# Layer 2 experts: tokens sorted once by pair of experts, both experts and the last norm in one tile

## The diff under test

A token is sorted once, by its pair of experts (28 pairs), into a table with one region for each pair. The gate builds one-hot arrays of 28 instead of 8 columns and scatters one row of 131 values for each token. While the attention phase runs, the first-layer weights of both experts of every pair are copied beside each other in memory. The new expert phase is unrolled over 91 tiles of 128 rows: it multiplies with both experts, adds both results and the row itself, normalises, and scatters finished rows into the output. The second-layer weights of all experts are loaded once and stay on chip; ScalarE copies the two of a tile into place. The variance's root comes from a bit trick and Newton steps on VectorE for eight tiles at a time, and GpSimd applies the norm. The combining phase is gone. A program-made list of whole tiles comes first and of partly filled ones after, and GpSimd clears the rows behind each region's end.

```diff
+PAIRS = [(a, b) for a in range(E1) for b in range(a + 1, E1)]
+NPAIR = len(PAIRS)
+LISTS = 2 * NPAIR
+ROWP = C + 3
...
+PAIR_BLOCKS = NT + 1
+SPARE_BLOCK = NPAIR * PAIR_BLOCKS
+PAIR_TILES = (NT * P + NPAIR * (P - 1)) // P
+FULL_TILES = -(-(NT * P - NPAIR * (P - 1)) // P)
...
+            if isinstance(it, int) and it == 1 and s < E1 - 1:
+                n, at0 = E1 - 1 - s, E1 * s + s + 1
+                sp.dma_start(w1_pairs[at0:at0 + n, :, 0, :], w1_of[s:s + 1].to_broadcast([n, P, F1])).then_inc(sem["c_w1_pairs"], 16)
+                sp.dma_start(w1_pairs[at0:at0 + n, :, 1, :], w1_of[s + 1:E1]).then_inc(sem["c_w1_pairs"], 16)
...
+        for a in range(E1 - 1):
+            n, at0 = E1 - 1 - a, FIRST_PAIR[a]
+            nc.gpsimd.iota(pair_code[:, :, at0:at0 + n], [[0, TPS], [-1, n]], base=(E1 - a) * E1 + E1 - a - 1,
+                           channel_multiplier=0, allow_small_or_imprecise_dtypes=True)
+            for k in range(2):
+                nc.gpsimd.iota(address[:, NPAIR * k + at0:NPAIR * k + at0 + n], [[PAIR_BLOCKS * 64 + 1, n]],
+                               base=at0 * PAIR_BLOCKS * 64 + a * E1 + a + 1, channel_multiplier=0,
+                               allow_small_or_imprecise_dtypes=True)
+        nc.gpsimd.memset(address[:, LISTS:LISTS + 1], float(SPARE_BLOCK * 64 + 1))
+        for k in range(2):
+            nc.gpsimd.iota(tile_at[:, k:k + 1], [[0, 1]], base=k, channel_multiplier=63 * k + 1,
+                           allow_small_or_imprecise_dtypes=True)
+        nc.gpsimd.iota(pair_row[:, :, :], [[0, TPS], [PAIR_BLOCKS * P, NPAIR]], base=0, channel_multiplier=0,
+                       allow_small_or_imprecise_dtypes=True).then_inc(sem["c_pair_codes"], 1)
...
-                for k in range(2):
-                    for u in range(TPS):
-                        pool.indirect_dma_start(dram["xs1"], bass.IndirectOffsetOnAxis(place[q][:, k, u:u + 1], 0),
-                                                x3[q][:, u, :], None).then_inc(sem[f"c_scatter_out{q}"], 16)
+                for u in range(TPS):
+                    pool.indirect_dma_start(dram["paired"], bass.IndirectOffsetOnAxis(place[q][:, u:u + 1], 0),
+                                            x3[q][:, u, :], None).then_inc(sem[f"c_scatter_out{q}"], 16)
...
-                nc.vector.tensor_tensor(hot2[:, :, :], rev[:, :, :], spread(who[:, 1, :]), ALU.is_equal).then_inc(sem["c_hot2"], 1)
-                dve.wait_ge(sem["c_hot2"], b - 1)
+                nc.vector.tensor_tensor(upper[:, :], who[:, 0, :], who[:, 1, :], ALU.max).then_inc(sem["c_pair"], 1)
+                nc.vector.tensor_tensor(lower[:, :], who[:, 0, :], who[:, 1, :], ALU.min).then_inc(sem["c_pair"], 1)
+                dve.wait_ge(sem["c_pair"], 2 * (b - 1))
+                nc.vector.scalar_tensor_tensor(code[:, :], upper[:, :], float(E1), lower[:, :], ALU.mult, ALU.add)\
+                    .then_inc(sem["c_code"], 1)
+                nc.vector.tensor_tensor(low_first[:, :], who[:, 0, :], who[:, 1, :], ALU.is_gt).then_inc(sem["c_order"], 1)
+                dve.wait_ge(sem["c_code"], b - 1)
                 wait(dve, sem["c_rank_ps"], b - 2)
-                nc.vector.tensor_tensor(hot[:, :, :], hot1[:, :, :], hot2[:, :, :], ALU.add).then_inc(sem["c_hot"], 1)
+                nc.vector.tensor_tensor(hot[:, :, :], pair_code[:, :, :],
+                                        code[:, :].rearrange("p (t a) -> p t a", a=1).to_broadcast([P, TPS, NPAIR]),
+                                        ALU.is_equal).then_inc(sem["c_hot"], 1)
+                dve.wait_ge(sem["c_order"], b - 1)
+                nc.vector.tensor_tensor(held[:, :], low_first[:, :], top[:, 0, :], ALU.mult).then_inc(sem["c_held"], 1)
+                nc.vector.scalar_tensor_tensor(high_first[:, :], low_first[:, :], 0.0, top[:, 0, :], ALU.is_equal, ALU.mult)\
+                    .then_inc(sem["c_held"], 1)
+                dve.wait_ge(sem["c_held"], 2 * (b - 1))
+                nc.vector.tensor_tensor(share[:, 0, :], held[:, :], top[:, 1, :], ALU.max)
+                nc.vector.tensor_tensor(share[:, 1, :], high_first[:, :], top[:, 1, :], ALU.max).then_inc(sem["c_share"], 1)
             if gate3:
                 bb, q = b - 2, par
                 dve.wait_ge(sem["c_rank_ps"], bb + 1)
-                nc.vector.tensor_tensor(at[:, :, :], p_g[:, 64:64 + TPS * E1].rearrange("p (t e) -> p t e", t=TPS),
-                                        base[:, :, :], ALU.add).then_inc(sem["c_at"], 1)
+                nc.vector.tensor_tensor(at[:, :, :], p_g[:, 64:64 + TPS * NPAIR].rearrange("p (t e) -> p t e", t=TPS),
+                                        pair_row[:, :, :], ALU.add).then_inc(sem["c_at"], 1)
                 nc.vector.tensor_reduce(batch_n[:, :], hot[:, :, :].rearrange("p t e -> p e t"), AX, ALU.add)\
                     .then_inc(sem["c_batch_n"], 1)
                 nc.vector.scalar_tensor_tensor(total[:, 0, :], top[:, 0, :], 1e-6, top[:, 1, :], ALU.add, ALU.add)\
                     .then_inc(sem["c_total"], 1)
                 dve.wait_ge(sem["c_at"], bb + 1)
-                nc.vector.tensor_tensor(at1[:, :, :], at[:, :, :], hot1[:, :, :], ALU.mult).then_inc(sem["c_at1"], 1)
-                nc.vector.tensor_tensor(at2[:, :, :], at[:, :, :], hot2[:, :, :], ALU.mult).then_inc(sem["c_at2"], 1)
+                nc.vector.tensor_tensor(at_mine[:, :, :], at[:, :, :], hot[:, :, :], ALU.mult).then_inc(sem["c_at_mine"], 1)
                 dve.wait_ge(sem["c_batch_n"], bb + 1)
                 nc.vector.tensor_tensor(seen[:, :], seen[:, :], batch_n[:, :], ALU.add).then_inc(sem["c_seen"], 1)
                 dve.wait_ge(sem["c_total"], bb + 1)
                 nc.vector.reciprocal(total[:, 1, :], total[:, 0, :]).then_inc(sem["c_rtotal"], 1)
                 if not isinstance(it, int) or bb >= 2:
-                    dve.wait_ge(sem[f"c_scatter_out{q}"], 128 * (it - 1))
+                    dve.wait_ge(sem[f"c_scatter_out{q}"], 64 * (it - 1))
                     nc.vector.tensor_scalar(x3[q][:, :, C], x3[q][:, :, C], float(2 * SEQ), None, ALU.add)
-                nc.vector.tensor_copy(x3[q][:, :, C + 1], who[:, 0, :])
...
-                    dve.wait_ge(sem["c_at1"], bb + 1)
-                    nc.vector.tensor_reduce(place[q][:, 0, :], at1[:, :, :], AX, ALU.add)
-                    dve.wait_ge(sem["c_at2"], bb + 1)
-                    nc.vector.tensor_reduce(place[q][:, 1, :], at2[:, :, :], AX, ALU.add)
+                    dve.wait_ge(sem["c_at_mine"], bb + 1)
+                    nc.vector.tensor_reduce(place[q][:, :], at_mine[:, :, :], AX, ALU.add)
...
+def phase_pairs(nc, dram, const, sem, ctx):
...
+    N, IN, LATE, G, FC = PAIR_TILES, 8, 32, 8, F1 // P
...
+        for n in range(N):
+            q = n % IN
+            if n >= IN:
+                sp.wait_ge(sem["d_res"], n - IN + 1)
+                sp.wait_ge(sem["d_dest"], n - IN + 1)
+                sp.wait_ge(sem["d_h_ps"], n - IN + 1)
+            if n == FULL_TILES:
+                sp.wait_ge(sem["d_tails_out"], 16 * NPAIR)
+            at = sp.value_load(tile_code[0:1, n:n + 1], min_val=0, max_val=CODE_MAX)
+            sp.dma_start(xs[q][:, :], block_rows[at >> 6]).then_inc(sem[f"d_xs_in{q}"], 16)
+            sp.dma_start(w1[q][:, :, :], dram["w1_pairs"][at & 63]).then_inc(sem[f"d_w_in{q}"], 16)
...
+        def normalise(m):
+            g, j, q = m // G, m % G, m % LATE
+            scalars = ln[g % (LATE // G)]
+            pool.wait_ge(sem["d_shift"], g + 1)
+            if m >= LATE:
+                pool.wait_ge(sem[f"d_out{q}"], 16 * (m // LATE))
+            nc.gpsimd.tensor_scalar(y[q][:, :], res[q][:, :], scalars[:, 1, j:j + 1], scalars[:, 4, j:j + 1],
+                                    ALU.mult, ALU.add).then_inc(sem["d_y_sb"], 1)
+        pool.wait_ge(sem["d_tails"], 1)
+        for p in range(NPAIR):
+            row = pool.value_load(tails[0:1, p:p + 1], min_val=p * PAIR_BLOCKS * P, max_val=p * PAIR_BLOCKS * P + NT * P)
+            pool.dma_start(dram["paired"][bass.ds(row, P), :], zeros[:, :]).then_inc(sem["d_tails_out"], 16)
+        normalise(0)
+        for m in range(N):
+            if m + 1 < N:
+                normalise(m + 1)
+            pool.wait_ge(sem["d_y_sb"], m + 1)
+            pool.wait_ge(sem["d_dest"], m + 1)
+            pool.indirect_dma_start(out_rows, bass.IndirectOffsetOnAxis(dest[m % LATE][:, 0:1], 0), y[m % LATE][:, :], None,
+                                    bounds_check=NT * P - 1, oob_is_err=False).then_inc(sem[f"d_out{m % LATE}"], 16)
...
+        for n in range(-1, N + 1):
+            if n + 1 < N:
+                q = (n + 1) % IN
+                pe.wait_ge(sem[f"d_xs_in{q}"], 16 * ((n + 1) // IN + 1))
                 wait(pe, sem["d_xsT_sb"], n)
+                nc.tensor.transpose(p_x[(n + 1) % 2][:, 0:P], xs[q][:, 0:C], ident[:, :]).then_inc(sem["d_xsT_ps"], 1)
+            if 0 <= n < N:
+                q = n % IN
```

(196 more changed lines are left out.)

292 lines of the change are left out of this document (51 added, 241 removed).

## The program it belongs to

```python
gate_scores = sigmoid(xf @ gate_w.T + balance_bias)           # (8192, 8)
topk_scores, topk_idx = top_k(gate_scores, 2)
topk_scores = topk_scores / (topk_scores.sum(-1, keepdims=True) + 1e-06)
comb = zeros((T, 8)).at[arange(T)[:, None], topk_idx].add(topk_scores)
h = silu(einsum('td,ehd->teh', xf, w1))                        # w1: (8, 256, 128)
expert_out = einsum('teh,edh->ted', h, w2)                     # w2: (8, 128, 256)
x = layernorm(xf + einsum('te,ted->td', comb, expert_out))
```

## The kernel as it stood

| | before |
|---|---|
| median of 3 runs | 1045.92 us (1043.99 to 1047.12) |
| span of the profiled execution | 1055.0 us |
| TensorE busy | 779.4 us (74%) |
| VectorE busy | 628.3 us (60%) |
| ScalarE busy | 553.4 us (52%) |
| GpSimd busy | 527.5 us (50%) |
| DMA traffic | 119.03 MB, mean 113 GB/s |

### Profiler output for the unedited kernel

How to read it: one execution, slowest core, us unless ns; L and a number is a source line. 1 busy time by engine, 2 the same in 40 slices (tenths; PEclk the granted TensorE clock), 3 DMA queues, 4 the chain that set the end, 5 groups by cost and what they waited for, 6 DMA issues and landing times. The chain is left out here.

```text
span 1055.0 us, 25825 instructions
## 1 busy us (share of the span) xinstructions
PE 779.4 (74%) x7713; PEld 574.7 (54%) x7713; DVE 628.3 (60%) x2891; ACT 553.4 (52%) x1477; POOL 527.5 (50%) x538
## 2 busy tenths in 40 slices
PE   5898989889862999996288888888506988887000
PEld 2565555656541888885155555555405977776000
DVE  3787777878860212121258888887525867666087
ACT  3675756666641333332257777777304645544056
POOL 4454544545451355445002555555542777777442
PEclk9999999999965999999579999999657999999555
DMA  3664342524322244331402222211127887673196
GB/s 93 233 188 116 67 87 56 93 54 76 72 49 74 87 129 127 115 94 58 133 22 61 82 80 79 76 58 42 42 65 197 259 243 207 205 204 97 57 258 178
DMA packets 146139, 119.03 MB, mean 113 GB/s; under 512 B 22921, under 2 KB 122383, under 8 KB 146064
## 3 DMA queue, kind: packets, MB, share of 16 engines
q1 hardware_dynamic: 127824, 82.09, 30.5%
q0 software_dynamic: 15616, 34.67, 9.2%
q10 hardware_dynamic: 2624, 1.36, 0.5%
HBM read 68.61 MB, written 47.65 MB: 110 GB/s over the span
## 5 line engine op out<-in xcount | busy, mean ns | idle before, releaser
L787 POOL DMA_INDIRECT scratch_xs<-c_x,c_place x128 | 123.9, 968 | 156.6 <-DVE c_x L1128 121.9
L1225 POOL DMA_INDIRECT scratch_told<-d_ys,d_dest x144 | 140.0, 972 | 70.6 <-issue 32.9
L522 POOL TENSOR_TENSOR a_prob<-a_prob,a_rinv 128x512 f32<-128x512 f32 x64 | 66.9, 1046 | 131.6 <-DVE a_rinv L486 128.5
L612 POOL DMA_INDIRECT scratch_moe<-b_ys,b_token x80 | 77.7, 972 | 99.7 <-DVE b_ys L684 76.7
L659 ACT ACTIVATE b_hT<-b_ps_h 128x320 f32<-128x320 f32 x128 | 55.9, 437 | 98.0 <-PE b_ps_h L637 87.0
L1252 PE MATMUL d_ps_h<-d_xsT,d_w 128*128 128x256 f32 x288 | 79.7, 400 | 17.0 <-DVE d_xsT L1337 15.9
L1283 ACT ACTIVATE d_ys<-d_xs,d_is_first 128x128 f32<-128x128 f32 x144 | 49.7, 393 | 66.5 <-DVE d_is_first L1343 66.5
L1260 PEld LDWEIGHTS d_ps_y<-d_w,d_hT 128*128 128x128 f32 x576 | 75.6, 192 | 3.6
L647 PE MATMUL b_ps_y<-b_w,b_hT 128*128 128x128 f32 x640 | 75.6, 278 | 0.7 <-issue 0.6
L1260 PE MATMUL d_ps_y<-d_w,d_hT 128*128 128x128 f32 x576 | 75.8, 275 | 0.0
L542 POOL DMA_INDIRECT scratch_slots<-a_y,a_slot x64 | 63.2, 988 | 24.7 <-issue 15.1
(11 more groups left out here) (217 smaller groups left out, 1989.8 us busy)
## 6 DMA issues: line engine op xcount, KB each, us to landing
d_w<-in_w SPq DMA_DIRECT2D x72, 256.0 KB
d_xs<-scratch_xs SPq DMA_DIRECT2D x72, 132.0 KB, 2.5
b_w<-in_w SPq DMA_DIRECT2D x32, 256.0 KB
e_told<-scratch_told SPq DMA_DIRECT2D x32, 256.0 KB, 3.7
scratch_slots<-a_zeros POOLq DMA_DIRECT2D x8, 645.0 KB, 4.6
b_xs<-scratch_slots SPq DMA_DIRECT2D x16, 322.5 KB, 3.3
a_xT<-in_xT SPq DMA_DIRECT2D x16, 256.0 KB
a_kexp<-a_kT SPq DMA_DIRECT2D x128, 32.0 KB
```

The source lines that it names most:

```text
L522: nc.gpsimd.tensor_tensor(e, e, rinv[t][:, :].rearrange("p (h a) -> p h a", a=1) .to_broadcast([P, H0, WIN]), ALU.mult).then_inc(sem["a_no ...
L612: pool.indirect_dma_start(dram["moe"], bass.IndirectOffsetOnAxis(token[par][:, t:t + 1], 0), ys[par][:, t, :], None, bounds_check=NT * P - ...
L787: pool.indirect_dma_start(dram["xs1"], bass.IndirectOffsetOnAxis(place[q][:, k, u:u + 1], 0), x3[q][:, u, :], None).then_inc(sem[f"c_scatt ...
L1225: pool.indirect_dma_start(dram["told"], bass.IndirectOffsetOnAxis(dest[q][:, t:t + 1], 0), ys[q][:, t, :], None, bounds_check=2 * NT * P - ...
```

## On the chip

New time over old: 0.963, so faster.

The kernel after took 1007.24 us (median of 4 runs) against 1046.52 us (median of 4 runs) of the kernel before on the same chip: 39.3 us less, a ratio of 0.963 with a 95% interval of 0.960 to 0.966. The forecast was 1031 us. The direction was right and the time lies in the range, at its lower edge, but the gain is more than twice the one forecast. The profiled execution of the kernel before is 8.5 us longer than the median of its runs, so differences between the two profiles add up to more than 39.3 us.

A forecast was written before the change was run, and what follows sets the result against it. The prediction took TensorE to bound the expert stage, with three engines close in the new tile. Its terms, 39 - 61 + 7 - 6 - 5 + 8 = -18 us, less a little caution, gave 1031 us, range 1006 to 1064.

The forecast's parts named there:

- TensorE bounds the expert stage: Expert stage of the kernel before: TensorE, busy 149.1 of 169 us, was said to set the pace.
- The tile at 2.4 us, +39 us for the loop: Expert tile loop: 91 tiles at 2.4 us make 218 us against 179 us before, adding 39 us.
- The combining stage gone and the drain, -61 + 7 us: Kernel's end: the 61 us combining stage goes; the drain grows from 16 to about 23 us, +7 us.
- The end of the attention stage, -6 us: Attention stage's end: four scatters a sequence instead of eight let it end 6 us sooner.
- the plan, -5 us: Expert stage, first memset to first load: 11.3 us before, shorter by about 5 us.
- The wider gate, +8 us: Gate: wider arrays, eight more small operations and iotas ahead of the attention stage cost about 8 us.
- The weight copy in memory: Weights copied in memory: issued early, the copy should hide; no time was given to it.
- The way to a slower kernel: Tile loop: GpSimd's normalising or VectorE's long chain makes a tile 2.8 us, the kernel 1067 us; slower overall 0.30.

## Review

### Why the prediction was right in direction and short by more than half

**The main cause.** The change takes 47 us out of what follows the last tile (79.9 to 32.8 us in the profiles), and the tile loop, which now does more work on TensorE in 91 turns instead of 72, pays only 5.5 us for it (179.2 to 184.7 us). It pays so little because the old loop wasn't bound by TensorE. It ran at 2.40 us a tile in the mean: 1.98 us while the ring of eight tiles of buffers filled, and then 2.54 us, the pace at which GpSimd does two scatters at 1.28 us each. The ring also let TensorE run ahead and left thirteen scatters to the drain, the stretch between VectorE's last sum and the last scatter. With one of the two scatters left out of the kernel before, the old tile fell to 2.02 us and the kernel from 1049.79 to 1011.5 us. The new tile needs one scatter and runs at TensorE's pace, 1.93 us.

**"TensorE bounds the expert stage": wrong for the kernel before.** The prediction read TensorE's 149.1 busy us of 169 as the bound. This misreading hid why the new loop would be cheap, but it isn't in the sum, which took the old loop's 179 us from the trace. The 20 idle us were the sign against it, and GpSimd's row had the answer: 132 scatters in 169 us is one every 1.28 us, the 0.97 us that each is busy plus 0.30 us of issue between them. Its 127.6 busy us look like 75% and are in fact a full queue. The Trainium skill ("Perfetto Trace Analysis", DMA Instruction — SWDGE (GPSIMD)) says that such an instruction's profiled end is the moment the descriptors are written, not the moment the data is there. The trace agrees: the new output scatters are busy 1.00 us and land 3.4 us after issue, so the busy rows show GpSimd's own work, and that alone filled the queue.

**The tile at 2.4 us, +39 us for the loop: the term that failed, mis-sized by 33 us.** The prediction gave TensorE 2.25 us a tile, took 2.4 us for the whole, and so had 91 tiles last 218 us instead of 179. The tile took 1.93 us in the steady loop, and the stretch 184.7 us, with some 9 us before the loop is in step, which the sum didn't have. This one term is more than the whole miss: by the cuts of the profiles the kernel gained 42.6 us where the sum had 18, and 7 us too much for the end and 2 us for the attention stage go the other way. The prediction took 0.13 us a pass from a group's busy time over its count. But a record lasts 0.275 us and the next starts 0.1135 us later, so a burst of eight is busy 7 x 0.1135 + 0.275 = 1.07 us and hides its last 0.16 us under the next group. Each group's quotient, 0.13 us, holds that overlap; the stretch's count doesn't: 169.98 us / 1498 records = 0.1135 us. Sixteen passes and a transpose are 1.93 us. On top came 0.15 us a tile of caution for three engines said to be close. They weren't in the way: without ScalarE's weight copies the changed kernel kept its time (ratio to the kernel before 0.962 against 0.963) and its 1.93 us a tile. In 170 us of the loop, 88.1 tiles, VectorE was busy 136.89 us, 1.55 us a tile instead of the estimated 2.1 to 2.3, and ScalarE 107.78 us, 1.22 us instead of some 2.

**The combining stage gone and the drain, -61 + 7 us: right in kind, 7 us too much.** The prediction took off the 61 us of the old last stage and gave 7 us to a longer drain. GpSimd's work after the last product was named rightly, but its 23 us came out by luck, as two errors cancel: eleven tiles were counted, which makes 2.1 us for each, and there were fourteen scatters with their norms at 1.66 us each, 22 us from VectorE's last sum at 973.1 to the last scatter's end at 995.4 us. But 10.5 us pass from there to the end of the span, and in the kernel before only some 3 from its last store. No row shows what those hold; the landing of the last scatter, 3.4 us, is part of it, the rest stays open. The fusing of the norm is one half of the whole gain: with pair tiles but the norm in a stage of its own the kernel took 1029.86 us (ratio 0.982, against 0.963). The other half comes with the sorting by pair: only two scatters remain after the last sum instead of thirteen (2 us instead of 16), and the stage, from its first load to the end, takes 45 us instead of 58, as it reads one array and adds nothing.

**The end of the attention stage, -6 us, and the plan, -5 us.** The plan, from the expert stage's first memset to its first load, was right: 6.6 us instead of 11.3. At the end of the attention stage 6 us were to go, as four scatters follow the last gate instead of eight. Two came. The last scatter did go out 6 us sooner after its addresses (4.3 instead of 10.4 us after the last gate operation began), but from its end to the next stage's first instruction 8.1 us pass instead of 4.1. What keeps the stages apart there wasn't tried.

**The wider gate, +8 us.** The prediction gave 8 us to wider gate arrays, more small operations and the iotas (GpSimd's filling of index tables). The attention stage is 3.7 us longer in all, and two us of gain are in that, so these cost about 6. For this stage the sum had +2 us against 3.7, close only because six us of gain became two and eight of cost became six. The first gated sequence comes 58.9 us after the stage's memset instead of 57.4, with the iotas (2.8 us busy), the gate and the copying of 7 MB of weights in it; the other fifteen take 207.1 us instead of 202.8, 0.29 us each. The weight copy in memory hid, as forecast: it has no more than a share of the first 1.5 us.

**The way to a slower kernel, 2.8 us a tile because GpSimd's norm or VectorE's chain holds it up: it didn't come.** GpSimd can hold VectorE up, but in the new tile not enough to matter. In the old combining stage, where GpSimd adds, a VectorE operation on 128x4 values with two tiles of on-chip memory as input took 0.95 us in the mean; in the norm stage without GpSimd the same operation took 0.16 us. The row of the kernel before, then that of the kernel with the norm in a stage of its own:

```profile
L1472 DVE SCALAR_TENSOR_TENSOR e_ln<-e_mv,e_ln 128x4 f32<-128x4 f32 x16 | 15.2, 952 | 0.5
...
L1507 DVE SCALAR_TENSOR_TENSOR e_ln<-e_mv,e_ln 128x4 f32<-128x4 f32 x16 | 2.6, 162 | 0.5
```

The Trainium skill ("SBUF — State Buffer", SBUF: two separate sides) calls the port pair that both share an exclusive lock, held for the whole instruction, when such a VectorE operation with two inputs in that memory meets a GpSimd operation that reads it. The trace agrees: 1.23 us in the median, beside additions of 1.26 us, and 0.16 us again in the stage's last turn, when GpSimd has nothing left to add. Most of these 16 operations lie on the chain of work that ended last, so 16 x (0.95 - 0.16) = 13 us of the old stage are an estimate of what GpSimd's adding cost there, as much as the 13 us by which the stage without it is shorter; no run took the adding out alone. In the new tile the norm on GpSimd lasts 0.45 us, and taking it out together with VectorE's statistics moved the tile only from 1.93 to 1.89 us.

### What to carry to other kernels

Read an engine's pace from start to start in the timeline of a steady stretch, not from busy time, and look at an early and a late stretch of a loop apart, as full buffers can change its pace on the way (1.98 us a tile here, then 2.54). Here a queue busy for 75% was the bound, and a group's busy time over its count overstated a matmul pass by 16% (0.1316 against 0.1135 us). When an engine with idle time seems to set the pace, look for a ring of buffers that another one frees late; a wait for a landed scatter names it. Count what runs after the last product with every engine else idle, and ask of a merged stage both what it saves and which engine's queue it shortens.

### What was unexpected in the hardware

A scatter of 128 rows costs GpSimd 0.97 us and 0.30 us between it and the next scatter; between the norm's end and a scatter the gap is only 0.17 us. So GpSimd spends 1.28 us a scatter in a row of scatters, and 1.66 us with a norm of 0.45 us beside it.

With TensorE relieved, the kernel met a limit that no wait on an engine had shown: SyncE issues two loads a tile every 1.88 us, 0.05 us under TensorE's tile. With 4 of the 16 passes taken from TensorE the tile fell only to 1.87 us and the kernel took only about 11 us less. The loads landed 2.8 us after issue in the median, so SyncE's issuing is the likely bound; no run changed it.

After a stage's last scatter by GpSimd, 8.1 us passed to the next stage in the kernel after and 10.5 us to the end of the span. In the kernel before 4.1 us passed at the end of the attention stage and 6.0 us at the end of the expert stage. The cause is open.
